# The last 28 expert tiles in a loop of their own, with two pairs of PSUM banks, products on VectorE and one ordered queue of loads

## The edit

The pipeline of steps ends with step 18 (`STEPS = NC + 3`). Slots 109 to 136 (28 tiles) run in a loop with one slot a turn on each engine. In it, odd slots use the PSUM banks SC0 and SC1 in place of TA and TB; the product is a VectorE operation; SyncE issues in each turn one row load, one weight load and one store; GpSimd does only gathers, chunk after chunk; VectorE adds the gathered chunks after every fifth slot, and the last four after the last slot.

```diff
-STEPS = max(COMBINE_AT) + 3
+STEPS = NC + 3
+LAST_STEP = SLOTS * (STEPS - 1)
+POOL_TILES = TILE_AT[LAST_STEP - 2] + 1
...
+def bank_x(q):
+    return SC0 if q > LAST_STEP and (q - LAST_STEP) % 2 else TA
+def bank_x2(q):
+    return SC1 if q > LAST_STEP and (q - LAST_STEP) % 2 else TB
...
+        late = [c for k in sorted(COMBINE_AT) if k >= STEPS - 2 for c in COMBINE_AT[k]]
+        def late_chunks(q):
+            return [c for i, c in enumerate(late) if min(LAST_STEP + 1 + 5 * i, LAST_SLOT) == q]
...
             def tile_store(t):
...
-                sp.wait_ge(s_mul, t + 1)
+                if t < POOL_TILES:
+                    sp.wait_ge(s_mul, t + 1)
+                else:
+                    sp.wait_ge(v_mul, t - POOL_TILES + 1)
...
+            for q in range(LAST_STEP, LAST_SLOT + 1):          # SyncE
+                if q + 4 in TILE_AT:
+                    rows_load(TILE_AT[q + 4])
+                if q + 5 in TILE_AT:
+                    weights_load(TILE_AT[q + 5])
+                tile_store(TILE_AT[q - 1])
+                for c in late_chunks(q - 1):
+                    store(c)
+            tile_store(TILE_AT[LAST_SLOT])
+            for c in late_chunks(LAST_SLOT):
+                store(c)
...
+            for q in (LAST_STEP - 3, LAST_STEP - 2):           # GpSimd
+                tile_out(TILE_AT[q])
+            first = COMBINE_AT[STEPS - 1][0]
+            for c in late[late.index(first):]:
+                for j in range(1 if c == first else 0, 4):
+                    gather(c, j)
...
+            tile_x(TILE_AT[LAST_STEP + 1])                     # ScalarE
+            for q in range(LAST_STEP, LAST_SLOT + 1):
+                if q + 2 in TILE_AT:
+                    tile_x(TILE_AT[q + 2])
+                if q + 1 in TILE_AT:
+                    tile_h(TILE_AT[q + 1])
...
             def tile_x3_x2(t):
                 dve.wait_ge(p_x2, t + 1)
-                if t >= 2:
+                if POOL_TILES <= t - 2:
+                    dve.wait_ge(v_mul, t - 1 - POOL_TILES)
+                elif t >= 2:
                     dve.wait_ge(s_mul, t - 1)
...
+            def tile_out(t):                                   # VectorE
+                dve.wait_ge(v_x32, t + 1)
+                dve.wait_ge(*stored(t - 3))
+                dve.tensor_tensor(yr[:, t % 3, :, :], x32[:, t % 2, 0, :, :], x32[:, t % 2, 1, :, :], ALU.mult).then_inc(v_mul, 1)
...
+            for q in range(LAST_STEP - 1, LAST_SLOT + 1):
+                tile_x3_x2(TILE_AT[q])
+                tile_out(TILE_AT[q])
+                for c in late_chunks(q):
+                    combine(c)
...
+            def tile_rows(q):                                  # PE
+                t = TILE_AT[q]
+                pe.wait_ge(s_xr[t % RING], 16 * (t // RING + 1))
+                if q == LAST_STEP + 1:
+                    pe.wait_ge(v_sub, at(NC, CB, 0))
+                else:
+                    pe.wait_ge(a_h, TILE_AT[q - 2] + 1)
+                for i in range(TP):
+                    last = pe.transpose(ps[:, bank_x(q), P * i:P * i + P], xr[:, t % RING, i, :], ident)
+                last.then_inc(p_tx, 1)
+            def tile_first(q):
+                t = TILE_AT[q]
+                pe.wait_ge(s_wt[t % WRING], 16 * (t // WRING + 1))
+                pe.wait_ge(a_xc, t + 1)
+                pe.matmul(ps[:, bank_x(q), T:2 * T], w1(t), xc[:, t % 4, :], start=True, stop=True).then_inc(p_g, 1)
+            def tile_second(q):
+                t = TILE_AT[q]
+                pe.wait_ge(a_h, t + 1)
+                if q == LAST_STEP:
+                    pe.wait_ge(v_x32, t)
+                elif q == LAST_STEP + 1:
+                    pe.wait_ge(v_sub, at(NC, CB, 0))
+                else:
+                    pe.wait_ge(v_x32, t - 1)
...
+            tile_rows(LAST_STEP + 1)
+            for q in range(LAST_STEP, LAST_SLOT + 1):
+                if q + 2 in TILE_AT:
+                    tile_rows(q + 2)
+                if q + 1 in TILE_AT:
+                    tile_first(q + 1)
+                tile_second(q)
```

More of the change, by code:

```diff
@@ L236, in build @@
             "dve_shared", "dve_part"))
-        v_x32, v_comb = sem("dve_tile_x3_x2"), sem("dve_rows_added")
+        v_x32, v_comb, v_mul = sem("dve_tile_x3_x2"), sem("dve_rows_added"), sem("dve_tile_product")
         v_nm1, v_nm2 = sem("dve_ln1_offset"), sem("dve_ln2_offset")
@@ L673, in tile_x @@
                     act.wait_ge(p_x2, t - 3)
-                act.activation(xc[:, t % 4, :], ps[:, TA, 0:T], ACT.Copy).then_inc(a_xc, 1)
+                act.activation(xc[:, t % 4, :], ps[:, bank_x(SLOT_OF[t]), 0:T], ACT.Copy).then_inc(a_xc, 1)
             def tile_h(t):
@@ L679, in tile_h @@
                     act.wait_ge(p_x2, t - 1)
-                act.activation(hb[:, t % 2, :], ps[:, TA, T:2 * T], ACT.Silu, bias=b1(t)).then_inc(a_h, 1)
+                act.activation(hb[:, t % 2, :], ps[:, bank_x(SLOT_OF[t]), T:2 * T], ACT.Silu, bias=b1(t)).then_inc(a_h, 1)
             def step(s):
@@ L959, in tile_x3_x2 @@
                 dve.wait_ge(p_x2, t + 1)
-                if t >= 2:
+                if POOL_TILES <= t - 2:
+                    dve.wait_ge(v_mul, t - 1 - POOL_TILES)
+                elif t >= 2:
                     dve.wait_ge(s_mul, t - 1)
-                dve.tensor_tensor(x32[:, t % 2, :, :, :], ps[:, TB, :].rearrange("p (k a d) -> p k a d", k=2, a=TP), b32(t),
+                dve.tensor_tensor(x32[:, t % 2, :, :, :], ps[:, bank_x2(SLOT_OF[t]), :].rearrange("p (k a d) -> p k a d", k=2, a=TP), b32(t),
                                   ALU.add).then_inc(v_x32, 1)
@@ L1205, in tile_x @@
                 last.then_inc(p_tx, 1)
+            def tile_rows(q):
[22 more added lines that the diff above has]
+                    pe.wait_ge(v_x32, t - 1)
+                for i in range(TP):
+                    pe.matmul(ps[:, bank_x2(q), P * i:P * i + P], xc[:, t % 4, P * i:P * i + P], w3(t), start=True, stop=True)
+                for i in range(TP):
+                    last = pe.matmul(ps[:, bank_x2(q), T + P * i:T + P * i + P], hb[:, t % 2, P * i:P * i + P], w2(t),
+                                     start=True, stop=True)
+                last.then_inc(p_x2, 1)
             def tile_up(t, rows):
```

## What the kernel has to compute

```python
x = x + tanh(g_xattn) * xattn(layernorm(x), ctx, ctx, mask, ...)
# ffn:
scores = softmax(xt @ gate_w.T); top_vals, idx = top_k(scores, 2)
xs = xt[:, None, :] * weights[:, :, None]
for e in range(8):
    h  = silu(xs @ w1[e].T + b1[e])
    x2 = h @ w2[e].T + b2[e]
    x3 = xs @ w3[e].T + b3[e]
    y += sum_k(x2 * x3 * (idx == e))
z = (silu(xt @ sw1.T) * (xt @ sw2.T)) @ sw3.T
x = x + tanh(g_ffn) * (y + z)
```

## Where the time went without the edit

| what | value |
|---|---|
| median of three runs | 777.55 us |
| the profiled execution | 781.21 us |
| its span in the profile | 779.4 us |
| PE, VectorE, ScalarE, GpSimd busy | 80%, 60%, 58%, 54% |
| DMA | 114.24 MB, mean 147 GB/s |

### Its profile

One profiled execution on the slowest core, in us unless ns is written; L12 is line 12 of the kernel. 1 busy time (PEld: TensorE's weight loads), 2 busy tenths in 40 slices (PEclk: granted clock), 3 DMA queues, 4 the chain that ended last, 5 costly groups with the idle time before them and its releaser, 6 DMA issues. The chain is left out here.

```text
span 779.4 us, 19407 instructions
## 1 busy us (share of the span) xinstructions
PE 625.0 (80%) x6820; PEld 500.9 (64%) x6820; DVE 467.5 (60%) x1325; ACT 449.4 (58%) x808; POOL 420.3 (54%) x479
## 2 busy tenths in 40 slices
PE   1587999996999999999999998999886565546530
PEld 0455776774788888787888886788765454434420
DVE  1444877877668776877777788777684622223131
ACT  2475787785877868777877775785644121112200
POOL 2000345445254644535677775776777655574773
PEclk9878999998999999999999999999999977788855
DMA  3347415417243554353564645455456466656532
GB/s 101 141 147 288 140 55 194 158 38 244 87 148 117 148 151 130 102 168 102 155 176 141 190 123 148 141 146 150 147 146 170 139 165 196 186 164 181 169 99 73
DMA packets 99711, 114.24 MB, mean 147 GB/s; under 512 B 11552, under 2 KB 65440, under 8 KB 99616
## 3 DMA queue, kind: packets, MB, share of 16 engines
q1 hardware_dynamic: 81216, 76.89, 33.7%
q0 software_dynamic: 8192, 16.79, 7.3%
q10 hardware_dynamic: 10208, 19.33, 6.9%
HBM read 68.54 MB, written 44.43 MB: 145 GB/s over the span
## 5 line engine op out<-in xcount | busy, mean ns | idle before, releaser
L476 POOL DMA_INDIRECT xbin<-xs,idx x128 | 126.8, 991 | 49.7 <-issue 34.1
L962 DVE TENSOR_TENSOR x<-ps,wt 128x512 f32<-128x512 f32 x99 | 68.0, 687 | 113.0 <-PE ps L1222 89.1
L503 POOL TENSOR_TENSOR yr<-x 128x256 f32<-128x256 f32 x99 | 74.2, 753 | 99.9 <-DVE x L962 99.0
L928 DVE TENSOR_REDUCE smax<-ps 128x8 f32<-128x512 f32 x128 | 87.5, 684 | 52.3 <-PE ps L1129 52.3
L495 POOL DMA_INDIRECT yg<-ybin,idy x96 | 93.1, 970 | 24.9 <-issue 21.7
L680 ACT ACTIVATE hb<-ps,wt 128x256 f32<-128x256 f32 x99 | 46.8, 473 | 98.4 <-PE ps L1213 84.7
L576 ACT ACTIVATE prT<-ps 128x512 f32<-128x512 f32 x128 | 76.0, 594 | 35.2 <-PE ps L1037 35.1
L933 DVE TENSOR_TENSOR pr<-ps,smax 128x512 f32<-128x512 f32 x128 | 88.5, 692 | 4.4
L674 ACT ACTIVATE xc<-ps 128x256 f32<-128x256 f32 x99 | 37.9, 383 | 89.6 <-PE ps L1204 89.4
L434 POOL TENSOR_TENSOR ve<-mv,eps_s 128x4 f32<-128x4 f32 x32 | 6.3, 198 | 154.0 <-DVE mv L801 154.0
L1037 PE MATMUL ps<-cst,pr 128*128 128x128 f32 x512 | 80.8, 281 | 2.2 <-ACT prT L576 2.2
(11 more groups left out here) (122 smaller groups left out, 1172.4 us busy)
## 6 DMA issues: line engine op xcount, KB each, us to landing
wt<-in_wcat SPq DMA_DIRECT2D x99, 320.5 KB, 3.1
xbin<-zero ACTq DMA_DIRECT2D x8, 2304.0 KB, 12.6
xr<-xbin SPq DMA_DIRECT2D x99, 128.0 KB, 2.9
ybin<-yr SPq DMA_DIRECT2D x99, 128.0 KB, 3.1
xin<-in_x SPq DMA_DIRECT2D x16, 256.0 KB, 3.8
cT<-in_ctxT SPq DMA_DIRECT2D x16, 256.0 KB
part<-in_x SPq DMA_DIRECT2D x16, 256.0 KB, 3.8
out<-part SPq DMA_DIRECT2D x16, 256.0 KB, 2.5
```

What stands on the lines that cost most here:

```text
L476: pool.indirect_dma_start(out=xbin[GROUP_OF[r] % 2], out_offset=bass.IndirectOffsetOnAxis(ap=idx[:, r, j // 2, i:i + 1], axis=0), in_=xs[: ...
L503: pool.tensor_tensor(yr[:, t % 3, :, :], x32[:, t % 2, 0, :, :], x32[:, t % 2, 1, :, :], ALU.mult).then_inc(s_mul, 1)
L928: dve.reduce_max(smax[:, r, :], s4, AX.X).then_inc(v_max, 1)
L962: dve.tensor_tensor(x32[:, t % 2, :, :, :], ps[:, TB, :].rearrange("p (k a d) -> p k a d", k=2, a=TP), b32(t), ALU.add).then_inc(v_x32, 1)
```

## A guess before measuring

The prediction took SyncE's issue times (2.8 us a tile) and nearly full DMA as the limit, 2.95 us a tile. Gains of 30 us from 27 tiles and about 4 from an earlier start took 777.5 to 743 us, range 731 to 758.

## Timing with the edit

The kernel now needs 4.6% less time.

The changed kernel took 743.89 us (median of four runs, 740.58 to 747.20) against 777.91 us before: ratio 0.9538, 95% interval 0.9485 to 0.9591, 34 us less. The profiled execution of after took 747.10 us, with a span of 745.3.

What follows compares the result with a forecast made beforehand.

Steps and rivals of the forecast that it cites:

- The second pair of PSUM banks: In the loop of the last tiles: two bank pairs let PE, ScalarE and VectorE overlap; no separate size given.
- PE's need: TensorE in the last tiles: about 2.2 us a tile, from 10.55 us for 4.9 tiles at a granted clock of 0.80.
- What held the row loads: SyncE's queue before: row loads behind stores awaiting GpSimd's products, themselves behind gathers; PE waits about 5 us each six-tile round.
- The pace of a tile: Loop of the last tiles: 2.95 us a tile in place of 4.07, over 27 tiles 30 us less.
- The sum for DMA: DMA in the loop: 576.5 KB a tile plus 64 KB a gather every 1.24 us, about 270 GB/s of some 284.
- The start: Start of the last tiles' loop: it begins earlier, which gains about 4 us.
- GpSimd's earlier gathers, about 10 us a chunk, fit behind the tiles' stores: GpSimd near the end: gathers of chunks before the last, about 10 us each, fit behind the tiles' stores.
- the 21.7 us of the prediction: Kernel's tail: stays as before, with span end 21.7 us after the last chunk's gathers start at 757.66.
- The way to the other side: SyncE's ordered queue holds loads behind stores awaiting products, full DMA stretches landings: 5 us a tile, about 800 us; slower 0.04.

## Afterwards

### Why the prediction was right, and which step was not

**The main cause.** The tiles of the end took 2.91 us each in place of 4.12, because three delays, which came in each round of six tiles (the six slots of a step), went together: row loads that SyncE issued late, products of GpSimd that stood behind gathers, and the order of the steps in which PE and ScalarE waited for each other. The second pair of PSUM banks, which the prediction counted on for the overlap of the engines, is not needed for it: without it the kernel took 743.27 us (0.9522 of the kernel before on the same chip, 95% interval 0.9460 to 0.9584), and with it 743.89 (0.9538, 0.9485 to 0.9591).

The numbers that show it: the whole change gains 4.6%. With the products put back on GpSimd, one after every two gathers, the kernel took 755.01 us (ratio 0.9680), 1.4% more; with SyncE's old order of loads and stores alone 751.07 us (0.9650), 1.1% more; and with PE and ScalarE in their old order and one pair of banks 753.35 us (0.9688), 1.7% more than with one pair of banks alone. None of these intervals reaches that of the whole change. Put alone into the kernel before, SyncE's new order gained nothing (0.9984, 0.9951 to 1.0018) and the products on VectorE 1.1% (0.9892), 1.2% in sum; with both of them in and PE's and ScalarE's order left as before (and gathers, additions and output stores placed as changed) the gain was 3.1%. The delays cover one another. In the kernel before, PE waited about 5 us for rows in a round; with the rows in time, VectorE waited 5.02 us there for a product behind six gathers.

Three things stay open. The run with the products back on GpSimd adds 28 products of 0.73 us to an engine that then has no pause, so its 1.4% measures that work, and not what products behind long runs of gathers cost. The new places of gathers, additions and output stores were never put back alone, and the new order on PE and ScalarE was never tried alone. And the granted clock of TensorE rose with the change, as told under PE's need; no run holds it fixed.

**What held the row loads.** The prediction had them late behind stores that wait for GpSimd's products, which stand behind gathers. That is a part of it. In the kernel before, from 640 to 738 us, SyncE waited 10.2 us (nine times) for products, but 12.9 us (ten times) with weight loads that need a buffer which VectorE's addition of the biases sets free. The load that ended PE's wait at 650.42 was a single one, issued at 647.98, and none of the three together, whose issue begins at 650.25. In the round from 641.73 to 666.16 the stores waited only 0.5 us for products, and the weight loads 4.9 for VectorE.

```profile
SPq L356 <- DVE x L962: 12.9, 10, 2.5
SPq L362 <- POOL yr L503: 10.2, 9, 6.7
```

**The pace of a tile.** The prediction took 2.95 us a tile, from SyncE's issue times (2.8) and nearly full DMA, for a gain of 30 us. It measured 2.91, and 32.7 us for 27 tiles. The figure held, and SyncE's queue is where the time goes as far as the trace tells: until its last row load, at 707.91, it waited only 1.7 us in 72 for other engines, and the chain of waits that ended last lies in it without a break from 653.97 to 680.45 us and again from 687.71. But the term was too small. The shortest distance of two row loads was 2.72 us, the mean 3.14; the tiles came faster than that because the first of them had their rows before the loop began and the last no longer waited for any. Between, from slot 112 to slot 134, a tile took 3.08 us (645.43 to 713.09). The sum for DMA does not come out either: 576.5 KB in 2.9 us and 64 KB in 1.24 us make 250 to 256 GB/s and not 270; measured were 241, at a mean share of 0.86. Whether SyncE or DMA sets the pace was not tested by a run that changes one of them.

The Trainium skill says in "DMA: Bandwidth & Descriptors", section "Issuing engines are not separate DMA queues", that issuing from several engines saves only the sequencer's time to initiate a DMA, "which is usually small relative to the DMA itself". Here it is not small: the shortest issue of a tile's three transfers takes 2.72 us, some 0.9 each, beside 3.3 us from issue to landing of a row load (median from 640 to 716 us of after).

**PE's need.** It was put at 2.2 us a tile at a granted clock of 0.80. After the change PE was busy 48.82 us of the 79.10 from 636.5 to 715.6 us, about 1.8 a tile, mostly at a granted clock of 1.00 (0.91 from 655 to 675). In the kernel before, PE sat idle for 4.93 us until 650.42, and from 650 to 656 us the granted clock was 0.50, the lower of its two levels (1.2 and 2.4 GHz); a group of four matmuls took 1.06 us there, and 0.61 from 661 to 672 us, at the higher one (1.00).

```profile
650.00:656.00 6.00, 4.93 (x18) 4.06 (x19) 0.69 (x1) 1.31 (x3) 4.55 (x6) 0.50 0.75 199
```

For the same 27 tiles PE was busy 62.7 us before (granted clock 0.79) and 47.3 after (0.98). How much of the gain goes with these 15 us is not shown. After the change PE is idle for over a third of the loop, so the error in its term did no harm.

**The start.** About 4 us were predicted from an earlier start of the loop; the biases of slot 109 are added at 638.02 in place of 641.12, 3.1 us.

**The step that failed: "GpSimd's earlier gathers, about 10 us a chunk, fit behind the tiles' stores".** They do not. Chunks 12 to 14 need the fourth group, whose last store landed just before 694.84 us; from there GpSimd made 32 gathers in a row, 1.28 us each, to 735.85, and the gathers of chunk 15 began at 726.04, over 8 us after the last tile's product (717.8). The time from the last tile's biases to the first gather of chunk 15 grew from 5.2 us (752.46 to 757.66) to 9.4, where no change was expected; from that gather to the end of the span it fell from the 21.7 us of the prediction to 19.3. Together 26.9 us became 28.6. So the sum was 32.7 + 3.1 - 1.7 = 34.1 us against 30 + 4 + 0 = 34. That the three terms, off by +2.7, -0.9 and -1.7 us, cancel to 0.1 is luck, and it hides a wrong picture of the end: this kernel ends with GpSimd's unbroken row of gathers behind the fourth group's stores, and the last tile had some 6 us to spare (its store, issued at 717.84, took 2.2 us to land). With SyncE's old order put back, the start of these gathers came 4.46 us later (699.30 against 694.84) and the end of the span 4.4 us (749.7 against 745.3).

**The way to the other side.** It was that one ordered queue holds loads behind stores that wait for products, 5 us a tile. Stores waited for products 5.8 us in all, four times: with the products right behind the biases on VectorE and the loads ahead in the queue, the wait does not build up. Landings did grow, from a median of 2.8 us for a row load and 3.1 for a weight load (from 640 to 738 us before) to 3.3 and 3.7 (640 to 716 us after), and the tiles still came every 2.91 us.

### What to carry to other kernels

Where several engines wait at the same place of a round, the wait that the trace names is only the one that came last: taking it away alone can gain nothing (779.1 us here, where the kernel before took 780.65 on the same chip), and its worth shows only once the others are gone. So before sizing one part, ask who would wait next at that place. And follow a serial engine to the end: here 32 gathers of 1.28 us behind one group's stores set the end, and the tiles behind that group could have come some 6 us later, by an estimate from the times of after, at no cost.

### What the runs showed of the hardware

A gather of 128 rows on GpSimd took 0.94 us, and longer only where it began beside certain work of VectorE. From 641 to 737 us of after there are 64 gathers. The 49 that began while VectorE ran nothing, or added the biases (one input in PSUM), took 0.94 or 0.95 us. Of the 15 that began while VectorE ran an instruction with both inputs in SBUF (an addition of gathered rows, or a product), ten took 0.97 to 1.47 and five 0.94; what tells the five from the ten is not shown. From the timelines of GpSimd and of VectorE:

```profile
712.99 0.94 POOL L531 DMA_INDIRECT pr<-ybin,idy  x1 [0.31 <-issue]
714.24 1.47 POOL L531 DMA_INDIRECT pr<-ybin,idy  x1 [0.30 <-issue]
```

```profile
714.15 1.53 DVE L1001 SCALAR_TENSOR_TENSOR part<-pr,tgf,part 128x512 f32<-128x512 f32 x2
```

The Trainium skill states in "SBUF — State Buffer", section "Who interferes with whom", that a VectorE instruction with two SBUF inputs contends with a GpSimd instruction that reads SBUF, and one with at most one, outside VectorE's two-port modes, does not. The gathers read their row numbers from SBUF; the 49 agree with this, and so do ten of the 15.
